# Attention on TensorE: score chunks of the next tile taken in turn with groups of transposes of this tile

### Which function is being tuned?

```python
# layer 0, "rotary heads": 4 heads of 16 channels, 2 key/value heads
scores = jnp.einsum('bhtd,bhsd->bhts', q, k) / jnp.sqrt(jnp.float32(HD))
causal = jnp.tril(jnp.ones((Tx, Tx), dtype=bool))
scores = jnp.where(causal[None, None], scores, jnp.float32(-1e+30))
att = jax.nn.softmax(scores, axis=-1)
y = jnp.einsum('bhts,bhsd->bhtd', att, v).transpose(0, 2, 1, 3).reshape(Bx, Tx, Cx)

# layer 1: 8 heads of 64 channels; k and v are weighted sums of 16 rows
# gathered from a table for each token and head
k = jnp.einsum('bnhk,bnhkd->bnhd', kv_scores, keys_table[ind])
v = jnp.einsum('bnhk,bnhkd->bnhd', kv_scores, values_table[ind])
sim = jnp.einsum('bihd,bjhd->bhij', q, k)
sim = jnp.where(causal, sim, neg)
attn = jax.nn.softmax(sim, axis=-1)
out = jnp.einsum('bhij,bjhd->bhid', attn, v)
```

### Which lines change?

On TensorE the function `score` now issues one chunk. Inside tile p the program takes in turn one chunk of tile p+1 and one group of tile p (its transposes, then the weighing of the group before) until both are used up. On ScalarE the exponential of tile p+1 keeps its place after the first group's copy, but where tile p+1 has three chunks it comes one group later, if there is one. VectorE's program is unchanged, and so are the costs by which the lanes are merged.

```diff
-                def score(p):
-
-                    t, rows = TILES[p], rows_in(p)
-                    for c, (a, b) in enumerate(CHUNKS[p]):
-                        n = first_chunk[p] + c
-                        if n >= SB:
-                            pe.wait_ge(*maxed(n - SB + 1))
-                        r, part = R + n % SB * 512, slice(n % halves * hd, (n % halves + 1) * hd)
-                        nc.tensor.matmul(psum[0:rows, r:r + b - a], qT[part, tile(t)], kT[part, a:b],
-                                         start=True, stop=True).then_inc(*scored.up())
+                def score(p, c):
+
+                    t, rows, (a, b) = TILES[p], rows_in(p), CHUNKS[p][c]
+                    n = first_chunk[p] + c
+                    if n >= SB:
+                        pe.wait_ge(*maxed(n - SB + 1))
+                    r, part = R + n % SB * 512, slice(n % halves * hd, (n % halves + 1) * hd)
+                    nc.tensor.matmul(psum[0:rows, r:r + b - a], qT[part, tile(t)], kT[part, a:b],
+                                     start=True, stop=True).then_inc(*scored.up())
...
-                score(0)
+                for c in range(len(CHUNKS[0])):
+                    score(0, c)
                 yield 2.0
                 for p in range(NT):
-                    if p + 1 < NT:
-                        score(p + 1)
-                    for i in range(first_group[p], first_group[p + 1]):
-                        turn(i)
-                        if i >= 1:
-                            weigh(i - 1)
+                    chunks = len(CHUNKS[p + 1]) if p + 1 < NT else 0
+                    groups = first_group[p + 1] - first_group[p]
+                    for at in range(max(chunks, groups)):
+                        if at < chunks:
+                            score(p + 1, at)
+                        if at < groups:
+                            i = first_group[p] + at
+                            turn(i)
+                            if i >= 1:
+                                weigh(i - 1)
                     yield cost(p)
                 weigh(n_groups - 1)
                 yield 1.5
...
                 for p in range(NT):
+                    after = min(max(len(CHUNKS[min(p + 1, NT - 1)]) - 2, 0), first_group[p + 1] - first_group[p] - 1)
                     for i in range(first_group[p], first_group[p + 1]):
                         fetch(i)
-                        if i == first_group[p] and p + 1 < NT:
+                        if i == first_group[p] + after and p + 1 < NT:
                             exponential(p + 1)
                     yield 0.0
```

### Where does the old version spend its time?

One profiled execution on the slowest core, in us unless ns is written; L12 is line 12 of the kernel. 1 busy time (PEld: TensorE's weight loads), 2 busy tenths in 40 slices (PEclk: granted clock), 3 DMA queues, 4 the chain that ended last, 5 costly groups with the idle time before them and its releaser, 6 DMA issues. The chain is left out here.

```text
span 14324.7 us, 127441 instructions
## 1 busy us (share of the span) xinstructions
PE 9013.3 (63%) x33792; PEld 5752.2 (40%) x33792; DVE 8973.5 (63%) x27112; ACT 5477.8 (38%) x12847; POOL 8160.7 (57%) x8204
## 2 busy tenths in 40 slices
PE   5754456676657666676667766676666766443376
PEld 3432223453435433454334433454334444332254
DVE  2266664667756676667856676666756677666623
ACT  1123332445434443444434443344424444333321
POOL 0037774677547673677636774577736776577700
PEclk6575556555765567555765557555675557555566
DMA  0012222222122212222122222122122221222210
GB/s 17 3 41 56 60 54 62 62 66 62 43 64 68 66 49 52 62 68 63 48 57 64 64 60 59 49 68 67 50 56 59 67 64 40 70 72 67 55 37 9
DMA packets 839532, 787.77 MB, mean 55 GB/s; under 512 B 627218, under 2 KB 672115, under 8 KB 838724
## 3 DMA queue, kind: packets, MB, share of 16 engines
q0 software_dynamic: 262400, 537.92, 14.3%
q1 hardware_dynamic: 576358, 241.20, 7.1%
HBM read 688.05 MB, written 90.49 MB: 54 GB/s over the span
## 5 line engine op out<-in xcount | busy, mean ns | idle before, releaser
L1710 POOL DMA_INDIRECT rows<-in_k_table,gidx x8192 | 8153.0, 995 | 5428.9 <-issue 2423.6
L1695 ACT ACTIVATE rows<-rows,wnow 128x128 f32<-128x128 f32 x8192 | 2575.5, 389 | 1569.3 <-DMA rows<-in_k_table,gidx 1555.1
L725 PE MATMUL psum<-kT,qT 64*128 64x512 f32 (+11 forms) x2880 | 1649.4, 835 | 743.9 <-DVE part_max L827 664.7
L827 DVE CUSTOM_DVE_ANT_0 probs<-psum,strip 128x512 f32<-128x512 f32 (+5 forms) x1440 | 755.1, 543 | 1704.1 <-PE psum L725 1696.0
L738 PE MATMUL psum<-sb_c_ident,probs 128*128 128x128 f32 (+2 forms) x4320 | 1072.0, 381 | 626.6 <-ACT turned_probs L797 395.5
L797 ACT COPY turned_probs<-psum 128x512 f32<-128x512 f32 (+3 forms) x1152 | 545.3, 473 | 2066.5 <-PE psum L738 2064.8
L1828 DVE TENSOR_REDUCE kv_tile<-rows 128x128 f32<-128x1152 f32 x512 | 1080.9, 2111 | 313.3 <-ACT rows L1695 173.0
L738 PEld LDWEIGHTS psum<-sb_c_ident,probs 128*128 128x128 f32 (+2 forms) x4320 | 685.9, 208 | 1428.9 <-issue 999.0
L1831 DVE TENSOR_REDUCE rows<-rows 128x128 f32<-128x1024 f32 x512 | 969.2, 1893 | 273.0 <-ACT rows L1695 147.3
L752 PE MATMUL psum<-v_h,turned_probs 128*128 128x65 f32 x4608 | 977.2, 375 | 126.7 <-DVE y_h L857 125.5
L752 PEld LDWEIGHTS psum<-v_h,turned_probs 128*128 128x128 f32 x4608 | 961.1, 301 | 153.3 <-issue 127.4
(11 more groups left out here) (447 smaller groups left out, 14519.7 us busy)
## 6 DMA issues: line engine op xcount, KB each, us to landing
rows<-in_k_table,gidx POOLq DMA_INDIRECT x8192, 2.5
dram_kv<-kv_tile SPq DMA_DIRECT2D x64, 512.0 KB
q_h<-dram_q SPq DMA_DIRECT2D x128, 256.0 KB
k_h<-dram_kv SPq DMA_DIRECT2D x128, 256.0 KB
dram_qpk<-qpkT SPq DMA_DIRECT2D x32, 576.0 KB
qt<-dram_qpk SPq DMA_DIRECT2D x72, 256.0 KB
dram_y<-y_h SPq DMA_DIRECT2D x64, 288.0 KB
y_all<-dram_y SPq DMA_DIRECT2D x8, 2304.0 KB, 11.0
```

Source lines behind the costliest of these rows:

```text
L725: nc.tensor.matmul(psum[0:rows, r:r + b - a], qT[part, tile(t)], kT[part, a:b], start=True, stop=True).then_inc(*scored.up())
L827: nc.vector.tensor_tensor_reduce(hb.probs[p % 2][0:rows, a:b], psum[0:rows, r:r + b - a], mask, 1.0, LOWEST, ALU.add, ALU.max, accum_out=h ...
L1695: ins = nc.scalar.activation(row(n, k), row(n, k), ACT.Copy, scale=wnow[:, t % 2, h, n % 4 * 4 + k:n % 4 * 4 + k + 1])
L1710: nc.gpsimd.indirect_dma_start(out=row(n, k), out_offset=None, in_=io["k_table"], in_offset=bass.IndirectOffsetOnAxis(ap=gidx[:, t % 2, h, ...
```

### How fast was the old version?

| | before |
|---|---|
| time, median of 3 runs | 14334.05 us (14331.37 to 14341.07) |
| profiled execution, its own time | 14326.5 us |
| span of the profiled execution | 14324.7 us |
| mean granted TensorE clock | 0.599 |
| TensorE busy | 9013.3 us (63%) |
| VectorE busy | 8973.5 us (63%) |
| ScalarE busy | 5477.8 us (38%) |
| GpSimd busy | 8160.7 us (57%) |
| score matmuls L725 busy | 1649.4 us |
| transposes L738 busy | 1072.0 us |

### Faster or slower?

Slower: a run takes 1.6% more time than it did.

The changed kernel takes 14565.87 us (median of 3 runs, 14562.1 to 14576.93) against 14334.05 us before: 1.0162 times as long, 95% interval 1.0139 to 1.0185. It is slower by 232 us.

The account below looks back on a forecast made before the run. Engine waits were taken as the bound: TensorE for drains, VectorE for scores, and GpSimd, running almost to the steady pass's end, for VectorE's reduces. 14334 - 16 (first pass) - 65 (steady passes) gave about 14250 us, range 14090 to 14450.

Parts of the forecast that it names:

- The change adds no work.: On TensorE: the change only puts transposes and weighing (1.1 + 1.3 us) into the wait between two score chunks.
- the sign: Whole kernel: faster by over 0.2% at chance 0.53, within 0.2% at 0.17, slower at 0.30.
- The late second chunk of the back heads: Back heads, two banks: second chunk now behind transposes, blocking VectorE and the gather's reduces; 40 tiles x 0.25 us = 10 us.
- the strongest way to slower: Back heads' late second chunk costs VectorE 1 us on each of 40 tiles, GpSimd feels all; 21 us a pass lost.
- The wait chain to GpSimd: Steady pass: a late back chunk blocks VectorE in order, the gather's reduces stand behind it, and GpSimd waits for them.
- The gain of the front heads: One score bank, drain waits filled: 4 heads x 4 us = 16 us in the first pass, 19 us per steady pass.
- the net of a steady pass: Gain of 19 us less charge of 10 us: 9 us, taken x 7 passes as 65 us.
- No change in the last pass: Back heads alone: a saved 0.88 us wait and a longer wait for the exponential cancel.
- the 0.88 us one that goes: Last pass, back heads alone: a wait of 0.88 us that the change was to save.
- the 1.46 us one that grows: Tile of keys 0 to 1023: transpose's existing wait for its exponential, 1.46 us, to grow as the last chunk directly precedes it.

### Why was the prediction wrong?

The forecast was about 14250 us, faster than before, with 14450 as the upper end of the range; 14565.87 were measured.

The main cause: in the back lane two neighbouring score chunks ran at the same time on different rows of TensorE, and the new order puts transposes and a weighing between them. With the order untouched and only that overlap taken away, the kernel took 14550.91 us, 216 us more than the kernel before. The new order in the back lane alone costs 320 us (14655.52 us). The changed kernel is 232 us slower, and not 320, because the front lane gives about 80 us back.

- **"The change adds no work."** This step failed, and with it the sign. The instructions are the same, but TensorE is busy 9584.3 us instead of 9013.3. The mean of one score matmul and the line's busy time, taken together, showed the overlap before anything was run: 2880 matmuls of 835 ns are 2405 us, the line was busy 1649.4 us. (Not all of these 756 us are the pairing: with all chunks of the back lane on the same rows 357 us of overlap are still shown, 2880 of 839 ns against 2059.2 us busy.) So did the timeline: four matmul instructions, for chunks of 512 and 384 keys, stood in 2.07 us, as two for 512 keys alone do. In the kernel's text it is `n % halves` in the row slice of the queries and keys. On this the Trainium skill, page "TensorEngine Tiling (Array Packing)", section "Tiling Modes", says that different tiles of the array can carry out their weight loads and matmuls in parallel. The trace agrees: 2.07 us for the pair, and 3.35 us once both chunks use the same rows.

- **The late second chunk of the back heads, charged with 10 us in a steady pass against a gain of 19.** The mechanism was real and its charge about right, and the strongest way to slower was built on it (21 us lost a pass, 14465 us, about 100 us short of the measured time), but it is the smaller part. With the new order in the back lane alone a steady pass takes 37.8 us more than before; taking the overlap away without moving anything gives 25.0 of these, which leaves about 13 for the order. With the chunks kept side by side but all of them late, a steady pass took 12.6 us more. So where the forecast had a gain of 19 and a charge of 10, the runs have a gain of 11.5, a charge of about 13, and 25 for the overlap that had no term; the changed kernel's steady pass is 24 us longer. In the heads of the last pass, at the same granted clock of 0.50, it is 54.0 us before, 58.4 without the overlap and 61.5 changed: 4.4 us for the overlap, 3.1 for the order.

- **The wait chain to GpSimd.** That held. GpSimd's busy time, its time without a shown wait and its one wait for the gather's indices together make 1514.3 us of a steady pass before and 1515.7 changed; what grew is its wait for VectorE's reduces, by 22.3 of the 23.8 us that this pass became longer. In one steady pass of each kernel that wait and the pass's length are 117.8 us and 1636.6 with the front lane alone in the new order, 135.1 and 1652.0 before, 147.3 and 1670.9 with the back chunks side by side but late, 154.8 and 1670.8 with them on the same rows, 157.4 and 1675.8 changed, 170.0 and 1689.6 with the back lane alone in the new order.

- **The gain of the front heads, 16 us in the first pass and 19 us in a steady one.** The first pass became 13.9 us shorter. With the new order in the front lane alone the whole kernel took 14254.1 us, 0.58% faster, and a steady pass 11.5 us less. The gain is there where the lane has one score bank, since its second chunk never overlapped the first. It was over-sized in the steady passes, and the second pass, front and gather alone, gained nothing (1452.6 and 1454.7 us). The sum also took the net of a steady pass seven times; six passes have all three lanes.

- **No change in the last pass.** This failed by 104 us, of 694.9. It was argued from two waits, the 0.88 us one that goes and the 1.46 us one that grows (to 2.16 us). Those two did nearly cancel (0.88 us gone, 0.70 more), but a head took 13.7 us more (61.5 against 47.8). Waits of ScalarE for the maximum show the later chunk; these are from stretches of about 7.3 heads each, first the kernel before (13680 to 14027 us), then the changed one (13811 to 14262 us):

```profile
ACT probs L786 <- DVE neg_max L831: 16.8, 15, 1.5
```

```profile
ACT probs L790 <- DVE neg_max L836: 104.3, 44, 4.2
```

  But the greatest single part is one that the prediction had no term for: the clock. Of the first seven heads TensorE ran six at a granted 0.64 before and all seven at 0.50 now, and a head of before takes 47.8 us at 0.64 and 54.0 at 0.50. That is 6.2 of the 13.7 us; 4.4 are the overlap and 3.1 the order.

What stays open is what sets the clock of the last pass. It was 0.50 to 0.55 in each of the seven heads of the three kernels whose back chunks do not overlap or overlap seldom (changed, new order in the back lane alone, same rows), and 0.53 to 0.59 where they overlap but come late. But with exactly the last-pass instructions of before it was 0.53 to 0.64 in the kernel with the new order in the front lane alone, and that pass took 714.2 us and not 694.9, in an execution that was the slowest of four (14270.52 us; the median is 14254.1). So some 20 us of the last pass's 104 may be chance of the clock's pattern; the 216 us for the overlap contain a share of the clock too (69 us of them are in the last pass). Nor do the runs part the two halves of the change in the back lane: ScalarE's exponential, one group later for tiles of three chunks, was not changed by itself in any run, so its share of what the order costs is not known.

### What carries over to other kernels?

Before matmuls are moved apart, compare their count times their mean with the busy time of their line. If the busy time is much smaller, neighbours may run side by side, and whatever is put between them takes that away. Some difference proves nothing: here 357 of 2416 us remained with all back chunks on the same rows. The timeline decides: two chunks in the time of one. Where one lane has a single score bank and the other has two banks and two row halves, the same reordering can be right for the first and wrong for the second, so it should be switched per lane. And an order that fills one engine's waits makes the last piece of a tile later for the engines behind it: price both.

### What did the runs show of the hardware?

TensorE's clock did not follow its busy time. Windows of 2 us in a head of the last pass, same columns as for the heads, the kernel before:

```profile
13958.00:13960.00 2.00, 2.00 (x7) 0.91 (x6) 0.00 (x0) 0.00 (x0) 0.00 (x0) 0.50 0.00 0
13960.00:13962.00 2.00, 1.97 (x8) 1.25 (x6) 1.22 (x5) 0.32 (x1) 0.00 (x0) 0.50 0.01 4
13962.00:13964.00 2.00, 1.59 (x12) 1.23 (x14) 0.11 (x1) 1.47 (x3) 0.00 (x0) 0.96 0.01 4
13964.00:13966.00 2.00, 1.12 (x9) 0.47 (x6) 1.24 (x5) 0.00 (x0) 0.00 (x0) 1.00 0.00 0
```

And the changed kernel, where from 14105 to 14127 us every window of 2 us is busy for 2.00 us:

```profile
14115.00:14117.00 2.00, 2.00 (x9) 1.54 (x8) 0.69 (x2) 0.39 (x1) 0.00 (x0) 0.50 0.00 0
...
14125.00:14127.00 2.00, 2.00 (x7) 1.42 (x7) 0.00 (x0) 0.00 (x0) 0.00 (x0) 0.50 0.00 0
```

Before, the granted clock rose from 0.50 to 1.00 (1.2 to 2.4 GHz) near 13962 us, behind a weighing, a pair of overlapping score chunks and a group of transposes. In the changed kernel 22 us without a gap stayed at 0.50. The Trainium skill, page "TensorE: Matmul & The Clock Gate", section "What's actually happening", says of the clock gate that "activity releases the throttle". The trace agrees on the two levels and, for the kernel before, on a rise behind work; in the changed kernel 22 us of work shown without a gap released nothing, and there the measurement decides.
